# Local attention re-sequenced: projections one batch sooner, scores and what follows one batch later

## The chip, the cores and the metric

The kernel runs on one core of a Trainium2 chip. The metric is the time of one execution on the device, in microseconds (us). The engines are TensorE (PE, with PEld for its weight loads), VectorE (DVE), ScalarE (ACT), GpSimd (POOL) and SyncE (SP), which issues most of the DMAs. Each engine works through its own instructions in the order in which they stand in the program, and engines wait for each other on semaphores.

## The reference

The program is a chain of four blocks on x of 32 batches x 128 tokens x 128 channels, in float32. The change touches the attention of the last block only, a two-layer local transformer. Cut to that:

```python
def _layer(x, wqkv, qs, ksc, wo, lg, lb, w1, b1, w2, b2):      # DEPTH = 2 layers
    h = shift_token(x)                       # half of the channels from the token before
    q, k, v = split(h @ wqkv, 3)             # 8 heads of 64
    q = l2norm(q) * qs
    k = l2norm(k) * ksc
    q, k = rotary_xpos(q, k)
    o = local_attention(q, k, v)             # window of 64, softmax, 128 tokens per batch here
    x = x + o @ wo
    h = shift_token(x)
    h = (h - mean(h)) / sqrt(var(h) + 1e-05) * lg + lb
    a, g = split(h @ w1 + b1, 2)
    return x + (a * gelu(g)) @ w2 + b2

x = x + L0_xattn(ctx, layernorm(x))          # stage a
x = x + L0_ffn(layernorm(x))                 # stage b: routed experts
x = x + L1_xattn(layernorm(x), ctx, ctx)     # stage c
x = x + L1_ffn(layernorm(x))                 # stage d: attention of a layer; stage f: its feed-forward; d, f, d, f
```

## The kernel before

Tokens lie on the 128 partitions, and a batch of 128 tokens is one tile. Stage d is a software pipeline over the 32 batches, run once for each layer. One step i of it is the function body in da_tensor, da_scalar, da_vector and da_pool (one for each engine), and it works on several batches: `it.b(lag)` is batch i - lag, and the code under it is that batch's share of the step. Nothing schedules this work: each engine runs its body in the order of the code, in a hardware loop of four steps per turn from step 8 to 31, and steps 0 to 7 and 32 to 38 are written out. Where stages meet, c_into_d, d_into_f and f_into_d set by hand which step of the old stage stands ahead of which step of the new one.

The share of one batch, in the order of its data, with the line of the profile (before) and the lag in brackets:

- Z: the input LayerNorm, on DVE, in layer 0 only (L1690, lag 0). SP then copies Z, shifted by a token, into d_zx by two DMAs.
- z: PE transposes d_zx (L1610, lag 1), ACT copies the high half of it to d_hTh (L1662), DVE subtracts for the low half d_hTl (L1734; semaphore d_hl).
- Projections: nine matmuls of 512 columns (L459 to L461, the helper `passes`), six for q and k into PSUM slot R[0], three for v into R[1] (lag 2).
- Squares d_sq on ACT (L1637), v copied by ACT (L1645); on DVE the sums d_ss (L1700), d_vv (L1705), and the rotary products d_A (L1706) and d_B (L1708, two instructions), which read the projections in PSUM (lag 2). POOL makes the roots d_r (L1754), adds d_B to d_A (L1756) and scales the keys (L1759).
- Scores: PE transposes d_A (L1567), ACT copies it to d_qT (L1641), PE adds the band and the scores (L1591, L1594); DVE takes the largest of each row (L1717) and makes d_nm (L1721); ACT the eight exponentials d_p (L708) (lag 3).
- PE transposes d_p (L1576), ACT copies d_pT (L1650), PE multiplies by v: PV (L1621) (lag 4).
- DVE divides: d_rc (L1680) and d_on (L1682; semaphore d_div); PE transposes d_on (L1584), ACT copies d_oT (L1654), PE multiplies by the output weights: wo (L1615); DVE adds to Z (L1739; semaphore d_add) (lag 5). SP copies the shifted Z to H2 by two DMAs.
- DVE takes the statistics of H2 for the feed-forward (L1729, L986, L988), POOL their root (L993) (lag 6).

The places in PSUM decide much of the waiting. The transposes of d_p write R[3], which holds the PV result that d_on reads, so they wait for d_div of the batch before; the transposed z, the v projection and the output projection share the two banks of R[1]; the row maxima are put into R[0].

Of the kernel before, what the change touches and what calls it, by code (L numbers as in the profile page):

```python
# [112 lines left out]
def program(nc, out, x_in, ctx_in, mask_in, wq0_in, wkv0_in, wo0_in, nrm0_in, wg_in, w1e_in, w3e_in, w2e_in,  # L113
            l1_in, wqkv_in, qks_in, wol_in, lng_in, w1l_in, b1l_in, w2l_in,
            ident_in, band_in, rot_in, keyi_in, head_in):
    with ExitStack() as ctx:
# [192 lines left out]
        d["r"] = at("d_r", [128, 2, 16])  # L309
# [1222 lines left out]
        def da_tensor(e, l):  # L1532
            t, B = d, NB * l

            def body(it):
# [3 lines left out]
                b = it.b(2)  # L1539
                if b is not None:  # L1540
                    x = [x[:, it.m(2, 2), :] for x in t["hT"]]
                    if first_batch(it, 3):
                        slot_free(e, l, 0)
                        slot_free(e, l, 1)
                    elif past(b - 1):
                        e.wait_ge(S("d_rot"), count(b - 1, 3, 3, base=B))
                        e.wait_ge(S("d_sq"), count(b - 1, base=B))
                    if it.seen(4):
                        e.wait_ge(S("d_max"), nth(it.upto(4, B), 2, 2))
                    e.wait_ge(S("d_hl"), count(b, base=B))  # L1550
                    for h in range(2):
                        mm = passes(e, qk_slot(it)[:, h, :], x, [w[:, 512 * h:512 * h + 512] for w in wqkv[l]])
                    mm.then_inc(S("d_qkp"), 1)
                    if first_batch(it, 2):
                        slot_free(e, l, 3)
                    if it.seen(2):
                        e.wait_ge(S("d_hl"), it.upto(2, B))
                    if it.seen(6):
                        e.wait_ge(S("d_add"), it.upto(6, B))
                    passes(e, v_bank(it), x, [w[:, 1024:1536] for w in wqkv[l]]).then_inc(S("d_vp"), 1)  # L1560
                b = it.b(3)
                if b is not None:
                    if it.seen(4):
                        e.wait_ge(S("d_exp"), it.upto(4, B))
                    e.wait_ge(S("d_key"), count(b, 3, 3, base=B))
                    for c in range(8):
                        mm = e.transpose(R[2][:, c // 4, 128 * (c % 4):128 * (c % 4) + 128],  # L1567
                                         t["A"][:, it.m(3, 2), 128 * c:128 * c + 128], ident[:])
                    mm.then_inc(S("d_qkTp"), 1)
                b = it.b(4)  # L1570
                if b is not None:
                    if it.seen(5):
                        e.wait_ge(S("d_div"), nth(it.upto(5, B), 2, 2))
                    e.wait_ge(S("d_exp"), count(b, base=B))
                    for c in range(8):
                        mm = e.transpose(R[3][:, c // 4, 128 * (c % 4):128 * (c % 4) + 128], t["p"][:, it.m(4, 2), c, :], ident[:])  # L1576
                    mm.then_inc(S("d_PT"), 1)
# [19 lines left out]
                if it.b(5) is not None or it.b(1) is not None:  # L1597
                    if it.seen(3):
                        e.wait_ge(S("d_v"), it.upto(2, B))
                    if it.static:  # L1600
                        if it.seen(3):
                            e.wait_ge(S("d_hl"), it.upto(2, B))
                        if it.seen(6):
                            e.wait_ge(S("d_add"), it.upto(6, B))
                b = it.b(1)
                if b is not None:
                    e.wait_ge(S(f"d_z_{it.m(1, 4)}"), 8 * (b + B) + 32 - 8 * it.m(1, 4))
                    if first_batch(it, 1, 1):
                        slot_free(e, l, 2 + it.i - 1)
                    e.transpose(z_bank(it), t["z"][:, it.m(1, 4), :], ident[:]).then_inc(S("d_zT"), 1)  # L1610
                b = it.b(5)
                if b is not None:
                    e.wait_ge(S("d_oTe"), count(b, base=B))
                    for c in range(4):
                        mm = e.matmul(R[1][:, 0, 0:128], t["oT"][:, c, :], wol[:, l, c, :], start=(c == 0), stop=(c == 3))  # L1615
                    mm.then_inc(S("d_wo"), 1)
                b = it.b(4)
                if b is not None:
                    e.wait_ge(S("d_pT"), count(b, base=B))
                    for h in range(HL):  # L1620
                        mm = e.matmul(R[3][:, h // 4, 65 * (h % 4):65 * (h % 4) + 65], t["pT"][:, 4 * (h % 2) + h // 2, :],  # L1621
                                      t["v1"][:, it.m(4, 4), h, :], start=True, stop=True)
                    mm.then_inc(S("d_PV"), 1)
            return body

        def da_scalar(e, l):
            t, B = d, NB * l

            def body(it):
                b = it.b(2)  # L1630
                if b is not None:
                    e.wait_ge(S("d_qkp"), count(b, base=B))
                    if past(b - 1):
                        e.wait_ge(S("d_rot"), count(b - 1, 1, 3, base=B))
                    elif l > 0:
                        e.wait_ge(S("f_gt"), count(NG - 1, 2, 3))
                    e.activation(t["sq"][:].rearrange("p (a b) -> p a b", a=2), qk_slot(it)[:], ACT.Square).then_inc(S("d_sq"), 1)  # L1637
                b = it.b(3)
                if b is not None:
                    e.wait_ge(S("d_qkTp"), count(b, base=B))  # L1640
                    e.activation(t["qT"][:].rearrange("p (a c) t -> p a (c t)", a=2), R[2][:], ACT.Copy).then_inc(S("d_qkT"), 1)  # L1641
                b = it.b(2)
                if b is not None:
                    e.wait_ge(S("d_vp"), count(b, base=B))
                    e.activation(t["v1"][:, it.m(2, 4), :, 0:DL], v_bank(it).rearrange("p (a b) -> p a b", b=DL), ACT.Copy)\  # L1645
                        .then_inc(S("d_v"), 1)
                b = it.b(4)
                if b is not None:
                    e.wait_ge(S("d_PT"), count(b, base=B))
                    e.activation(t["pT"][:].rearrange("p (a c) t -> p a (c t)", a=2), R[3][:], ACT.Copy).then_inc(S("d_pT"), 1)  # L1650
                b = it.b(5)
                if b is not None:
                    e.wait_ge(S("d_OT"), count(b, base=B))
                    e.activation(t["oT"][:].rearrange("p c t -> p (c t)"), R[1][:, 1, :], ACT.Copy).then_inc(S("d_oTe"), 1)  # L1654
                b = it.b(1)
                if b is not None:
                    e.wait_ge(S("d_zT"), count(b, base=B))
                    if it.b(5) is not None:
                        e.wait_ge(S("d_wo"), count(it.b(5), base=B))

                    m = it.m(1, 2)
                    e.activation(t["hT"][0][:, m, :], z_bank(it), ACT.Copy).then_inc(S("d_hh"), 1)  # L1662
                b = it.b(3)
                if b is not None:
# [436 lines left out]
```

## Time and profile before

| | |
|---|---|
| median of 3 runs | 1675.53 us (1673.87 to 1734.53) |
| the profiled execution | 1675.3 us, its span 1673.5 us |
| busy: PE, DVE, ACT, POOL | 1484.8, 1259.0, 1113.7, 890.5 us |
| mean granted clock of TensorE | 0.972 of full speed |
| layer 0 of stage d | first d_nm at 914.2 us, last addition to Z at 1217.7 us |
| layer 1 of stage d | first d_nm at 1299.15 us, last addition to Z at 1602.5 us |
| chain that ended last, by engine | DVE 41%, PE 25%, ACT 18%, issue 10%, POOL 3% |

The shares of busy time are means over stages with different limits. Stage d takes some 300 us for each layer, and what bounds it is to be read from one turn of its loop. A matmul's end is modelled, so on PE the distance from start to start tells more than the duration.

### The profile page before, as it was taken

How to read it: one execution, taken by the hardware profiler on the slowest of the kernel's cores; microseconds unless marked ns; L12 is line 12 of the kernel's file. 1: busy time of each engine (PE TensorE's matmuls, PEld its weight loads, DVE VectorE, ACT ScalarE, POOL GpSimd, SP SyncE). 2: the span in 40 equal slices, each digit the busy share in tenths (PEclk: the TensorE clock that was granted, in tenths of full speed). 3: DMA queues.
4: the chain of work that ended last, by engine and by line, in shares of the span. 5: the costliest groups of instructions: out<-in, count | busy, mean ns of one | idle time of the engine just before them, and what ended most of it. 6: DMA issues, size and time to landing. Idle time of an engine off the chain costs nothing.

```text
span 1673.5 us, 38825 instructions
## 1 busy us (share of the span) xinstructions
PE 1484.8 (89%) x12380; PEld 1228.1 (73%) x12443; DVE 1259.0 (75%) x3064; ACT 1113.7 (67%) x2630; POOL 890.5 (53%) x789
## 2 busy tenths in 40 slices
PE   4888888888878997999995999999888999999888
PEld 3777777677767876777774888888676788888766
DVE  5888888888846557788874888888665677777766
ACT  4887777677745557787783777777532777777632
POOL 4667777677723104454423777777402677777500
PEclk8999999999989998999997999999999999999999
DMA  9700000000012222000000000000000000000000
GB/s 377 305 2 9 11 10 11 7 17 11 12 40 82 84 72 76 17 19 16 19 8 8 13 16 13 16 13 15 7 10 4 9 16 13 15 13 15 9 18 38
DMA packets 75548, 61.25 MB, mean 37 GB/s; under 512 B 40256, under 2 KB 61120, under 8 KB 74688
## 3 DMA queue, kind: packets, MB, share of 16 engines
q1 hardware_dynamic: 71360, 51.69, 9.6%
q0 software_dynamic: 4096, 8.40, 1.7%
q8 instruction: 50, 0.82, 0.2%
q14 instruction: 42, 0.34, 0.1%
HBM read 21.30 MB, written 30.41 MB: 31 GB/s over the span
## 4 chain that ended last, share of the span: by engine, by line
DVE 41%; PE 25%; ACT 18%; issue 10%; POOL 3%; DVEq 1%; DMA 1%; SPq 0%; ACTq 0%; POOLq 0%
ACT d_p L708 10%; DVE slot L1717 5%; DVE d_ss L1700 5%; DVE d_B L1708 4%; DVE d_A L1706 4%; PE slot L459 4%; ACT d_sq L1637 4%; PE slot L460 3%; PE slot L461 3%; PE slot L1836 3%; PE slot L547 2%; PE slot L1137 2%; DVE c_nm L1379 2%; DVE a_mx L728 2%; PE slot L623 2%
## 5 line engine op out<-in xcount | busy, mean ns | idle before, releaser
L1754 POOL TENSOR_TENSOR d_r<-d_vv,nhalf 128x16 f32<-128x16 f32 x64 | 186.1, 2907 | 211.6 <-DVE d_vv L1705 211.6
L993 POOL TENSOR_TENSOR rs<-mv,nhalf 128x1 f32 (+1 forms) x160 | 93.1, 582 | 267.2 <-DVE mv L988 198.4
L708 ACT ACTIVATE d_p<-slot,d_nm,d_r 128x128 f32<-128x128 f32 x512 | 185.9, 468 | 51.8 <-DVE d_nm L1721 51.7
L708 ACT ACTIVATE a_p<-slot,a_nm,a_rq 128x77 f32<-128x77 f32 x512 | 164.0, 430 | 36.8 <-DVE a_nm L732 36.8
L1700 DVE TENSOR_REDUCE d_ss<-d_sq 128x16 f32<-128x1024 f32 x64 | 78.1, 1220 | 98.9 <-ACT d_sq L1637 98.9
L1756 POOL TENSOR_TENSOR d_A<-d_A,d_B 128x1024 f32<-128x1024 f32 x64 | 151.2, 2363 | 0.0
L708 ACT ACTIVATE c_p<-slot,c_nm 128x77 f32<-128x77 f32 x512 | 117.9, 362 | 15.0 <-DVE c_nm L1379 14.8
L1621 PE MATMUL slot<-d_v,d_pT 128*128 128x65 f32 x1024 | 121.4, 272 | 0.0
L1621 PEld LDWEIGHTS slot<-d_v,d_pT 128*128 128x128 f32 x1024 | 119.6, 192 | 0.0
L1347 ACT ACTIVATE c_pT<-slot 77x1024 f32<-77x1024 f32 x64 | 67.7, 1058 | 44.6 <-PE slot L1271 44.6
L1048 POOL TENSOR_TENSOR a_rq<-a_vvq,nhalf 128x16 f32<-128x16 f32 x32 | 93.3, 2917 | 0.0
L1717 DVE TENSOR_REDUCE slot<-slot 128x8 f32<-128x1024 f32 x64 | 78.9, 1233 | 14.0 <-PE slot L1594 11.1
L1479 POOL DMA_INDIRECT c_yg<-answers,c_gi x64 | 67.0, 1047 | 36.7 <-POOL c_gi L1475 26.3
L1637 ACT ACTIVATE d_sq<-slot 128x1024 f32<-128x1024 f32 x64 | 67.7, 1058 | 25.0 <-PE slot L461 25.0
L1594 PEld LDWEIGHTS slot<-d_qT 64*128 64x128 f32 x1024 | 63.2, 190 | 28.0 <-issue 28.0
L1271 PE MATMUL slot<-ident,c_p 128*77 128x128 f32 x512 | 72.6, 287 | 10.6 <-ACT c_pT L1347 10.4
L1708 DVE TENSOR_TENSOR d_B<-slot,T 128x512 f32<-128x512 f32 x128 | 81.9, 681 | 0.0
L1864 ACT ACTIVATE f_gl<-slot,b1l 128x512 f32<-128x512 f32 (+1 forms) x48 | 32.9, 685 | 73.0 <-PE slot L461 73.0
L1641 ACT ACTIVATE d_qT<-slot 128x1024 f32<-128x1024 f32 x64 | 65.7, 1027 | 19.4 <-PE slot L1567 19.4
L571 PE MATMUL slot<-a_kb,a_qT 128*128 128x154 f32 x512 | 77.5, 294 | 0.8 <-ACT a_pT L667 0.8
L1615 PE MATMUL slot<-wol,d_oT 128*128 128x128 f32 x512 | 74.0, 287 | 4.6 <-ACT d_oT L1654 4.6
L1009 POOL DMA_INDIRECT routed<-r_xn,r_ps x64 | 64.8, 1012 | 24.8 <-issue 15.8
(283 smaller groups left out, 4541.1 us busy)
## 6 DMA issues: line engine op xcount, KB each, us to landing
routed<-zero SPq DMA_DIRECT2D x2, 9216.0 KB, 48.1
b_x<-routed SPq DMA_DIRECT2D x80, 64.0 KB, 1.8
answers<-b_y SPq DMA_DIRECT2D x40, 128.0 KB
X<-in_x SPq DMA_DIRECT2D x2, 1024.0 KB, 8.1
d_zx<-Z SPq DMA_DIRECT2D x64, 32.0 KB
H<-Z SPq DMA_DIRECT2D x64, 32.0 KB
out<-f_o SPq DMA_DIRECT2D x8, 256.0 KB, 2.0
d_zx<-Z SPq DMA_DIRECT2D x64, 31.8 KB
```

What stands on the lines that cost most here:

```text
L571: mm = e.matmul(R[slot][:, k // 2, 2 * SK * (k % 2):2 * SK * (k % 2) + 2 * SK], a["qT"][:, c, :], a["kb"][:, it.m(2, 2), c // 2, :], start ...
L708: i = e.activation(t["p"][:, h, :], R[slot][:, k // nbank, nk * (k % nbank):nk * (k % nbank) + nk], ACT.Exp, bias=t["nm"][:, h:h + 1], sca ...
L993: return e.tensor_tensor(rs[:, bass.ds(b, 1)], mv[:, bass.ds(b, 1), 1:2].rearrange("p a b -> p (a b)"), nhalf[:, 0:1], ALU.pow)
L1048: e.tensor_tensor(a["rq"][:, it.m(1, 2), :], a["vvq"][:], nhalf[:, 0:16], ALU.pow).then_inc(S("a_rq"), 1)
L1615: mm = e.matmul(R[1][:, 0, 0:128], t["oT"][:, c, :], wol[:, l, c, :], start=(c == 0), stop=(c == 3))
L1621: mm = e.matmul(R[3][:, h // 4, 65 * (h % 4):65 * (h % 4) + 65], t["pT"][:, 4 * (h % 2) + h // 2, :], t["v1"][:, it.m(4, 4), h, :], start= ...
L1637: e.activation(t["sq"][:].rearrange("p (a b) -> p a b", a=2), qk_slot(it)[:], ACT.Square).then_inc(S("d_sq"), 1)
L1700: e.tensor_reduce(t["ss"][:, p, :], t["sq"][:].rearrange("p (h d) -> p h d", d=DL), AX.X, ALU.add)\
L1708: i = e.tensor_tensor(Bt[:, :, :, 32 * h:32 * h + 32], qk[:, :, :, 32 - 32 * h:64 - 32 * h], T2[:, l, :, 32 * h:32 * h + 32].unsqueeze(2). ...
L1717: e.tensor_reduce(R[0][:, 0, 0:8], R[2][:].rearrange("p a (j k) -> p a j k", k=128), AX.X, ALU.max, negate=True)\
L1754: e.tensor_tensor(t["r"][:, p, :], t["vv"][:, p, :], nhalf[:, 0:16], ALU.pow).then_inc(S("d_key"), 1)
L1756: e.tensor_tensor(t["A"][:, p, :], t["A"][:, p, :], t["B"][:, p, :], ALU.add).then_inc(S("d_key"), 1)
```

## The change

The batch lags are changed: z and the projections of a batch stand in the same step (lag 1), the squares and the copy of v with them; the rotary products stay at lag 2; scores and exponentials go from 3 to 4, PV from 4 to 5, division, output projection and the addition to Z from 5 to 6, the statistics from 6 to 7. Within a step the order on each engine is new:

- PE: transposes of d_A, of d_p, of z; scores; transposes of d_on; nine projections; PV; wo.
- ACT: d_qT, d_hTh, d_pT, d_oT, exponentials, d_sq, d_v.
- DVE: Z's LayerNorm, d_rc, d_on, d_A, d_B, d_hTl, row maxima, d_nm, d_ss, d_vv, statistics, addition to Z.
- POOL: d_A plus d_B, then the root d_r, then the scaled keys.

The transposed z, the transposed d_on and wo now share the second bank of R[1]; the row maxima go into its first bank, which the v projection fills; d_r has four buffers in place of two. Which instructions a batch needs, and their shapes, stay as they were.

```diff
 # da_tensor, one step
-    b = it.b(2)     # projections: wait d_rot 3 and d_sq of b-1, d_max, d_hl; passes ...
-    b = it.b(3)     # transposes of d_A
-    b = it.b(4)     # transposes of d_p
-    b = it.b(5)     # transposes of d_on
-    b = it.b(3)     # band and scores
-    b = it.b(1)     # transpose of z
-    b = it.b(5)     # wo
-    b = it.b(4)     # PV
+    b = it.b(4)     # transposes of d_A
+    b = it.b(5)     # transposes of d_p
+        if it.seen(6):
+            e.wait_ge(S("d_div"), nth(it.upto(6, B), 2, 2))
+    b = it.b(1)     # transpose of z
+    b = it.b(4)     # band and scores
+    b = it.b(6)     # transposes of d_on
+            if it.seen(1):
+                e.wait_ge(S("d_hl"), it.upto(1, B))
+            e.wait_ge(S("d_div"), count(b, 2, 2, base=B))
+    b = it.b(1)     # projections
+            elif past(b - 1):
+                e.wait_ge(S("d_rot"), count(b - 1, 1, 3, base=B))
+            e.wait_ge(S("d_hl"), count(b, base=B))
...
+            if it.seen(4):
+                e.wait_ge(S("d_max"), nth(it.upto(4, B), 2, 2))
+            passes(e, v_bank(it), x, [w[:, 1024:1536] for w in wqkv[l]]).then_inc(S("d_vp"), 1)
+    b = it.b(5)     # PV
+    b = it.b(6)     # wo
+            e.wait_ge(S("d_oTe"), count(b, base=B))
+                mm = e.matmul(R[1][:, 1, 0:128], t["oT"][:, c, :], wol[:, l, c, :], start=(c == 0), stop=(c == 3))
 # da_vector, one step
-    b = it.b(5)     # d_rc, d_on
     b = it.b(0)     # Z (layer 0)
+    b = it.b(6)     # d_rc, d_on
+            e.wait_ge(S("d_PV"), count(b, base=B))
     b = it.b(2)
-            # d_ss, d_vv, d_A, d_B
+            # d_A, d_B
+    b = it.b(1)     # d_hTl
-    b = it.b(3)     # row maxima into R[0], d_nm
-    b6 = it.b(6)    # statistics
-    b = it.b(1)     # d_hTl
-    b5 = it.b(5)    # addition to Z
-            # rest of the statistics
+    b = it.b(4)     # row maxima into R[1], d_nm
+    b = it.b(2)     # d_ss, d_vv
+    b6 = it.b(7)    # statistics, all of them
+    b5 = it.b(6)    # addition to Z
+            e.wait_ge(S("d_wo"), count(b5, base=B))
+            e.tensor_tensor(rows(Z, b5), rows(Z, b5), R[1][:, 1:2, 0:128], ALU.add).then_inc(S("d_add"), 1)
 # c_into_d
             step(NB, 4, d, 0)
             step(NB, 4, d, 1)
             step(NB, 4, c, NB + 4)
-            step(NB, 4, d, 2)
             step(NB, 4, c, NB + 5)
             step(NB, 4, c, NB + 6)
+            step(NB, 4, d, 2)
 # d_into_f
+            step(NB, 4, d, NB + 4)
             if split:
                 step(NG, 2, f, 1, [0], 1)
-                step(NB, 4, d, NB + 4)
+                step(NB, 4, d, NB + 5)
                 step(NG, 2, f, 1, [1, 2], 1)
...
-            step(NB, 4, d, NB + 5)
             step(NB, 4, d, NB + 6)
```

In this diff the lines with a comment stand for the code under that lag; the others are lines of the program.

On DVE, in the loop of layer 0, where one step ends and the next begins (before; `[waits ...]` names the semaphores, ISA and REGISTER_ALU are the sequencer's own):

```order
L1734 TENSOR_TENSOR d_hTl<-slot,d_hTh 128x128 [waits d_hh]
L1739 ISA [waits d_wo]
L1739 TENSOR_TENSOR Z<-Z,slot 128x128
L984 REGISTER_ALU
L986 BN_AGGR agg<-st 128x2 [waits ac_bn]
L988 ISA [waits ac_ag]
L988 TENSOR_TENSOR mv<-agg,eps 128x2
L1680 RECIPROCAL d_rc<-slot 128x8 [waits d_PV]
L1681 ISA
L1682 TENSOR_TENSOR d_on<-slot,d_rc 128x512 [waits d_div]
L1690 ISA x2
L1690 TENSOR_SCALAR Z<-X,mv,rs 128x128
```

The same place now:

```order
L988 TENSOR_TENSOR mv<-agg,eps 128x2
L1731 ISA [waits d_wo]
L1731 TENSOR_TENSOR Z<-Z,slot 128x128
L1670 ISA x2
L1670 TENSOR_SCALAR Z<-X,mv,rs 128x128
L1677 RECIPROCAL d_rc<-slot 128x8 [waits d_PV]
L1678 ISA
L1679 TENSOR_TENSOR d_on<-slot,d_rc 128x512 [waits d_div]
L1689 TENSOR_TENSOR d_A<-slot,T_121 128x1024 [waits d_qkTp,d_sq]
L1691 TENSOR_TENSOR d_B<-slot,T_122 128x16x32 x2
L1699 TENSOR_TENSOR d_hTl<-slot,d_hTh 128x128 [waits d_hh]
```

The addition to Z, which waits for wo, now stands directly ahead of Z's LayerNorm, the division, the rotary products and d_hTl.

On PE, in the same loop, from the transposes of d_A to wo (before; behind wo come PV, L1621, and the nine projections, L459 to L461):

```order
L1567 MATMUL slot<-ident,d_A 128x128 [waits d_key,d_exp]
L1567 MATMUL slot<-ident,d_A 128x128 x7
L1576 MATMUL slot<-ident,d_p 128x128 [waits d_exp,d_div]
L1576 MATMUL slot<-ident,d_p 128x128 x7
L1584 MATMUL slot<-ident,d_on 128x128 [waits d_div,d_oTe]
L1584 MATMUL slot<-ident,d_on 128x128 x3
L1591 MATMUL slot<-bandb,identb 128x512 [waits d_qkT]
L1591 MATMUL slot<-bandb,identb 128x512
L1594 MATMUL slot<-d_qT 128x128 x8
L1607 ISA [waits d_v]
L1610 MATMUL slot<-ident,d_zx 128x128 [waits d_z_0]
L1615 MATMUL slot<-wol,d_oT 128x128 [waits d_oTe]
```

Now, from the end of one step into the next:

```order
L1607 MATMUL slot<-d_v_201,d_pT 128x65 x7
L1614 MATMUL slot<-wol,d_oT 128x128 [waits d_oTe]
L1614 MATMUL slot<-wol,d_oT 128x128 x3
L1541 REGISTER_ALU [waits d_exp]
L1543 MATMUL slot<-ident,d_A 128x128 [waits d_key]
L1543 MATMUL slot<-ident,d_A 128x128 x7
L1552 MATMUL slot<-ident,d_p 128x128 [waits d_exp,d_div]
L1552 MATMUL slot<-ident,d_p 128x128 x7
L1562 ISA [waits d_add]
L1563 MATMUL slot<-ident,d_zx 128x128 [waits d_z_1]
L1569 MATMUL slot<-bandb,identb 128x512 [waits d_qkT]
```

wo is now the last of a step, with only the transposes of d_A between it and the transposes of d_p, which wait for the division.

On PE, where stage c (c_p, c_pT) runs out and layer 0 begins (before):

```order
L1610 MATMUL slot<-ident,d_zx 128x128 [waits d_z_0,ac_expa,d_con,split]
L1271 MATMUL slot<-ident,c_p 77x128 [waits ac_expa,ac_pTb]
L1271 MATMUL slot<-ident,c_p 77x128 x7
L1271 MATMUL slot<-ident,c_p 77x128 [waits ac_expb,ac_pTa]
L1271 MATMUL slot<-ident,c_p 77x128 x7
```

Now:

```order
L1563 MATMUL slot<-ident,d_zx 128x128 [waits ac_expa,d_z_0,d_con,split]
L459 MATMUL slot<-wqkv0h,d_hTl 128x512 [waits d_hl]
L460 MATMUL slot<-wqkv0l,d_hTh 128x512
L461 MATMUL slot<-wqkv0h,d_hTh 128x512
L459 MATMUL slot<-wqkv0h,d_hTl 128x512
L460 MATMUL slot<-wqkv0l,d_hTh 128x512
L461 MATMUL slot<-wqkv0h,d_hTh 128x512
L459 MATMUL slot<-wqkv0h,d_hTl 128x512 [waits ac_expb]
L460 MATMUL slot<-wqkv0l,d_hTh 128x512
L461 MATMUL slot<-wqkv0h,d_hTh 128x512
L1271 MATMUL slot<-ident,c_p 77x128 [waits ac_expa,ac_pTb]
```

The projections of batch 0 now stand ahead of the last transposes of stage c.

## Rows read from the trace of the kernel before

**Rows 1.** One line, L1721 (d_nm), in the loop of layer 0, then of layer 1.

```profile
L1721 DVE TENSOR_TENSOR d_nm<-slot,d_r x28: 166/166/167, 932.7 to 1182.1; 128x8 f32<-128x8 f32 x28
...
L1721 DVE TENSOR_TENSOR d_nm<-slot,d_r x27: 166/167/167, 1327.3 to 1567.4; 128x8 f32<-128x8 f32 x27
```

**Rows 2.** The chain of waits, 1000 to 1060 us, shares by line.

```profile
by line: ACT d_p L708 27.8%; DVE d_ss L1700 14.4%; DVE d_A L1706 13.1%; DVE slot L1717 12.4%; DVE d_B L1708 12.2%; ACT d_sq L1637 11.3%; issue 4.6%; DVE d_vv L1705 2.0%; DVE d_nm L1721 1.8%; DVEq L1704 0.3%; DVEq L1699 0.2%; ACTq L84 0.1%
```

**Rows 3.** Timeline of PE, one step in layer 0: start us, duration us, line.

```profile
1053.68 0.50 PE L459 MATMUL slot<-wqkv0h,d_hTl 128*128 128x512 f32 x1
...
1056.00 1.09 PE L1567 MATMUL slot<-ident,d_A 128*128 128x128 f32 x8
1056.93 1.04 PE L1576 MATMUL slot<-ident,d_p 128*128 128x128 f32 x8
1057.80 0.60 PE L1584 MATMUL slot<-ident,d_on 128*128 128x128 f32 x4
...
1058.77 1.16 PE L1594 MATMUL slot<-d_qT 64*128 64x128 f32 x16
1059.86 0.33 PE L1610 MATMUL slot<-ident,d_zx 128*128 128x128 f32 x1
1060.10 1.16 PE L1615 MATMUL slot<-wol,d_oT 128*128 128x128 f32 x8
1061.10 1.90 PE L1621 MATMUL slot<-d_v,d_pT 128*128 128x65 f32 x16
1062.88 0.50 PE L459 MATMUL slot<-wqkv0h,d_hTl 128*128 128x512 f32 x1
```

**Rows 4.** Timeline of DVE, the same step.

```profile
1053.55 0.28 DVE L1739 TENSOR_TENSOR Z<-Z,slot 128x128 f32 x1
...
1054.47 0.20 DVE L1680 RECIPROCAL d_rc<-slot 128x8 f32<-128x8 f32 x1
1054.71 0.69 DVE L1682 TENSOR_TENSOR d_on<-slot,d_rc 128x512 f32<-128x512 f32 x1
1055.31 0.43 DVE L1690 TENSOR_SCALAR Z<-X,mv,rs  x1
1056.97 1.22 DVE L1700 TENSOR_REDUCE d_ss<-d_sq 128x16 f32<-128x1024 f32 x1 [1.23 <-ACT d_sq L1637]
...
1058.31 1.22 DVE L1706 TENSOR_TENSOR d_A<-slot,T 128x1024 f32<-128x1024 f32 x1
...
1060.76 1.23 DVE L1717 TENSOR_REDUCE slot<-slot 128x8 f32<-128x1024 f32 x1
```

**Rows 5.** Timeline of all engines at the end of layer 0: four hand-offs.

```profile
1197.89 0.69 DVE L1682 TENSOR_TENSOR d_on<-slot,d_rc 128x512 f32<-128x512 f32 x1
1198.64 1.97 PE L1576 MATMUL slot<-ident,d_p 128*128 128x128 f32 x8 [2.06 <-DVE d_on L1682]
...
1211.01 1.13 PE L1615 MATMUL slot<-wol,d_oT 128*128 128x128 f32 x8 [1.26 <-ACT d_oT L1654]
...
1212.18 0.29 DVE L1739 TENSOR_TENSOR Z<-Z,slot 128x128 f32<-128x128 f32 x1 [2.12 <-PE slot L1615]
```

**Rows 6.** Timeline where layer 0 begins.

```profile
886.16 0.45 PE L1610 MATMUL slot<-ident,d_zx 128*128 128x128 f32 x1 [7.59 <-DMA d_zx<-Z]
886.40 1.91 PE L1271 MATMUL slot<-ident,c_p 128*77 128x128 f32 x8
...
904.76 0.79 PE L459 MATMUL slot<-wqkv0h,d_hTl 128*128 128x512 f32 x1 [4.35 <-DVE X L1439]
...
908.77 1.30 PE L1567 MATMUL slot<-ident,d_A 128*128 128x128 f32 x8
```

**Rows 7.** Windows: stretch, length, busy us of PE, PEld, DVE, ACT, POOL, PEclk, DMA, GB/s.

```profile
100.00:450.00 350.00, 301.51 (x2312) 251.40 (x2312) 305.37 (x788) 266.90 (x582) 247.28 (x246) 1.00 0.03 10
885.00:899.00 14.00, 10.53 (x89) 8.97 (x90) 2.03 (x5) 2.32 (x3) 0.00 (x0) 0.50 0.02 4
960.00:1180.00 220.00, 218.20 (x1693) 184.97 (x1715) 179.53 (x358) 168.06 (x335) 161.56 (x96) 1.00 0.06 14
```

More of the change, by code:

```diff
@@ L1538, in body @@
                     e.wait_ge(S("d_con"), 7)
-                b = it.b(2)
+                b = it.b(4)
                 if b is not None:
[L1541 to L1560, printed above, removed]
-                b = it.b(3)
-                if b is not None:
-                    if it.seen(4):
-                        e.wait_ge(S("d_exp"), it.upto(4, B))
+                    if it.seen(5):
+                        e.wait_ge(S("d_exp"), it.upto(5, B))
                     e.wait_ge(S("d_key"), count(b, 3, 3, base=B))
@@ L1567, in body @@
                         mm = e.transpose(R[2][:, c // 4, 128 * (c % 4):128 * (c % 4) + 128],
-                                         t["A"][:, it.m(3, 2), 128 * c:128 * c + 128], ident[:])
+                                         t["A"][:, it.m(4, 2), 128 * c:128 * c + 128], ident[:])
                     mm.then_inc(S("d_qkTp"), 1)
-                b = it.b(4)
[L1571 to L1577, printed above, removed]
                 b = it.b(5)
@@ L1596, in body @@
                     mm.then_inc(S("d_S"), 1)
[L1597 to L1604, printed above, removed]
+                b = it.b(6)
+                if b is not None:
+                    if it.seen(7):
+                        e.wait_ge(S("d_add"), it.upto(7, B))
+                    if it.seen(1):
+                        e.wait_ge(S("d_hl"), it.upto(1, B))
+                    e.wait_ge(S("d_div"), count(b, 2, 2, base=B))
+                    for c in range(4):
+                        mm = e.transpose(R[1][:, 1, 128 * c:128 * c + 128], t["on"][:, it.m(6, 2), 128 * c:128 * c + 128], ident[:])
+                    mm.then_inc(S("d_OT"), 1)
@@ L1621, in body @@
                         mm = e.matmul(R[3][:, h // 4, 65 * (h % 4):65 * (h % 4) + 65], t["pT"][:, 4 * (h % 2) + h // 2, :],
-                                      t["v1"][:, it.m(4, 4), h, :], start=True, stop=True)
+                                      t["v1"][:, it.m(5, 4), h, :], start=True, stop=True)
                     mm.then_inc(S("d_PV"), 1)
+                b = it.b(6)
+                if b is not None:
+                    e.wait_ge(S("d_oTe"), count(b, base=B))
+                    for c in range(4):
+                        mm = e.matmul(R[1][:, 1, 0:128], t["oT"][:, c, :], wol[:, l, c, :], start=(c == 0), stop=(c == 3))
+                    mm.then_inc(S("d_wo"), 1)
             return body
```

197 lines of the change are left out of this document (100 added, 97 removed).

## The prediction, made before the change was run

> **What bounds the kernel now.** I read first the distance between steps, since stage d repeats itself: d_nm is written once for each batch, and its first and last start divided by the number of steps between them give 249.4/27 = 9.24 us a step in layer 0 and 240.1/26 = 9.23 us in layer 1 [rows 1]. About 52 such steps are 480 of the 1673.5 us of the span, and the change touches nothing outside stage d and its borders. Then the chain of waits over 60 us of the loop, some six and a half steps: it names only ScalarE and VectorE, in the ring exponentials, d_sq, d_ss, d_vv, d_A, d_B, row maxima, d_nm, exponentials [rows 2]. So a step lasts as long as this ring takes. But the window shows TensorE busy for 218.2 of 220 us at full clock [rows 7], and the starts on PE lie in one row without a hole of note: 1053.68 to 1062.88 is 9.20 us [rows 3]. The ring is the bound by a hair; TensorE's own instructions are the next one, hardly shorter. VectorE is busy for 179.5 of 220 us and has the time to spare, as its idle 1.23 us before d_ss shows [rows 4, 7].
>
> **What the ring's end can give.** In the new order d_ss no longer stands between the exponentials and the row maxima: d_A and d_B of a step use squares made at the end of the step before, and the maxima come before d_ss. The old ring is cut. What it can give is bounded by TensorE. A step's work there, from start to start [rows 3]: transposes of d_A 0.93, of d_p 0.87, of d_on with the two band matmuls 0.97, scores 1.09, z 0.24, wo 1.00, PV 1.78, and the projections, which show 2.32 with a short wait for the exponentials in it; twice as long a row at half clock shows 4.01 (904.76 to 908.77) [rows 6], so 2.0 is the lower end, and I take 2.2. That is 9.08 us. The whole gain to be had is 0.16 us a step, 8 us in 52 steps, if nothing new is waited for.
>
> **What is new.** VectorE's addition to Z waits for wo. Before, wo stood ahead of PV and the projections, and the addition had its result long before it was needed. Now wo is the last of a step on TensorE and the addition the last of the step on VectorE, and behind it in VectorE's queue stand, at the top of the next step, Z's LayerNorm (layer 0 only), d_rc, d_on, d_A, d_B and d_hTl. TensorE waits for two of these: the transposes of d_p overwrite what d_on reads, so they wait for d_on, and the transposes of d_on wait for d_hTl. Moving PV ahead of wo doesn't help d_on, which is still behind the addition. This closes a ring through both engines, and I sum it from the start of wo to the start of the next wo.
>
> From wo's first matmul to the addition, where VectorE stood waiting for it: 1212.18 - 1211.01 = 1.17 [rows 5]. The addition 0.28, LayerNorm 0.43, from d_rc to d_on 0.24, d_on 0.69 [rows 4]. From the end of d_on to the transposes of d_p, which stood waiting: 1198.64 - 1198.58 = 0.06 [rows 5]. Together 2.87. On TensorE then, all in one queue [rows 3]: transposes of d_p 0.87, z 0.24, band, scores and transposes of d_on 0.97 + 1.09, projections 2.2, PV 1.78: 7.15. The ring takes 10.02 us in layer 0. In layer 1 there is no LayerNorm: 9.59 us. In the meantime TensorE does the rest of wo and the transposes of d_A (1.00 + 0.93) and then stands still for about 0.9 us a step, 0.5 in layer 1.
>
> The second way round is as long: 1.17, addition, LayerNorm, d_rc and d_on as above, then d_A and d_B 2.45 (1058.31 to 1060.76), d_hTl 0.28 like the addition, 0.06 to TensorE [rows 4, 5], transposes of d_on 0.44 (half of the eight of d_p), projections 2.2, PV 1.78 [rows 3]: 10.02. So a quicker d_on alone would change nothing.
>
> These sums have two sides. Instructions on VectorE that don't need each other start some 0.09 us before the one ahead has ended (LayerNorm at 1055.31, d_on until 1055.40) [rows 4], twice in layer 0, and weights of TensorE loaded ahead may save 0.2: 9.64 and 9.30 at the low end. The loop's code has register instructions ahead of the addition and the LayerNorm, which now lie in the ring, and a branch every fourth step; no row shows them by themselves. As the start of d_on lies 0.04 behind the end of d_rc in the same code, I give them between 0 and 0.25 a step: 10.27 and 9.84 at the high end. The two corrections pull against each other, so I keep the sums.
>
> **The steps that pay.** The ring exists once an addition to Z precedes, from step 7 on. Layer 0 pays 10.02 - 9.24 = 0.78 us on 25 steps, 19.5 us. Layer 1 pays 9.59 - 9.24 = 0.35 us on 26 steps, and layer 0 the same on step 32, which has no LayerNorm: 9.5 us. Together 29 us (low end 25 x 0.40 + 27 x 0.06 = 12, high end 25 x 1.03 + 27 x 0.60 = 42).
>
> **The borders.** Into layer 0 the nine projections of batch 0 now precede stage c's last transposes on TensorE, which came right behind z at 886.40 at half clock [rows 6, 7]: the 4.01 us of rows 6 are added to the end of stage c. Scores come a step later, but steps 0 to 5 lack wo and run shorter than 9.24, and the projections that moved forward are not to be done later. At the end of a layer one more step runs out, with steps 33 to 35 free of projections (2.2 us each) against step 34 before. I take +3 us for both layers. Nothing excludes a gain: before, TensorE idled 4.35 us at 904.76 [rows 6], and such holes may fill. Bounds: -4 and +10.
>
> **Moved at no price.** d_r is now made behind d_A plus d_B, but the keys are wanted two steps later, and d_r has four buffers. SP sends H2's two copies behind the addition and then those of the next Z; the transposes of z want theirs a whole step later, and the statistics stand at the end of VectorE's step. Were that cover lost, PE would wait for a DMA at z, as it did for up to 7.59 us at 886.16 [rows 6]. The v projection waits for the step's row maxima, since they lie in its bank: maxima start when the scores end and d_nm follows 1.27 us later [rows 4], while transposes of d_on and six projections lie between on TensorE (0.44 + 1.5): met by some 0.3 us, and if the maxima slip by more, v slips with them. ScalarE's step, 168 of 220 us busy [rows 7], has no row in the new ring.
>
> **Forecast.** 29 + 3 = 32 us more than the profiled execution, which took 1675.3 us and stands at the median of 1675.5: 1707 us, 1.9% slower. 2% (33.5 us) is about what a measurement of this kernel can tell from no change, so the forecast sits just inside that line. Its own bounds are 12 - 4 = +8, 1683, and 42 + 10 = +52, 1727. I give this ring 0.86, somewhat more of it below 2% than above.
>
> **Rival one: not slower, TensorE's own work.** The ring is harmless if VectorE comes to the addition later than wo's result, so that nothing waits there. Then a step is 9.08 us: 1675 - 8 + 3 = 1670. The point from which it decides: behind d_hTl VectorE has maxima, d_nm, d_ss, d_vv and the statistics, about 1.27 + 0.2 + 1.25 + 0.2 + 1.0 = 3.9 us; TensorE from d_hTl to wo's result has 0.44 + 2.2 + 1.78 + 1.17 = 5.6 us [rows 3 to 5]. By these rows VectorE waits 1.7 us, so this needs an error of that size: 0.09. Even here 2% faster (1642) is out of reach of TensorE's 9.08 us.
>
> **Rival two: the clock of TensorE.** A still stand of 0.9 us in each step is new in a loop that had none. Half clock, 1.2 GHz, was granted at 885 to 899 us [rows 7], behind 7.59 us in which PE waited for a DMA [rows 6]. But from 100 to 450 us PE was busy for only 301.5 of 350 us, in a loop with waits of this kind, and ran at full clock, 1.00 [rows 7]; the new loop has 9.1 of 10 us busy. Against that row stands the Trainium skill, "TensorE: Matmul & The Clock Gate", section "A second HAM failure mode: psum-queue depth-cycling": a kernel whose TensorE paused briefly between groups of matmuls in each iteration went back and forth between the two clocks. The trace of this kernel does not agree, by the row just named. If it happened here for an eighth of the loop, 7.15 us of each step's ring would take twice as long there: 52 x 7.15 / 8 = 46 us more, 1753. I give it 0.05.
>
> **Chances.** Faster by over 2%: 0.02. Within 2%: rival one and a little more than half of the forecast, 0.54. Slower by over 2%: the rest of the forecast and rival two, 0.44. The range for 8 in 10 is the forecast's own, 1683 to 1727; below it lies rival one, above it rival two.
>
> **What would show it.** d_nm 10.0 us apart in layer 0 and 9.6 in layer 1; the chain of waits runs through wo, the addition to Z, d_on, the transposes of d_p, the projections and PV, with no d_ss and no exponentials in it; VectorE idle before the addition for some 1.7 us a step, put down to wo; PE idle before the transposes of d_p, put down to d_on; clock 1.00 in both loops. Steps of 9.1 us would make the first rival right. Wrong above all would be the forecast if VectorE were not held at the addition, or if layer 1 paid as much as layer 0.

## The result, and the profile after

The changed kernel takes 1706.33 us (median of 8 runs, 1703.01 to 1706.74), the kernel before beside it 1676.07: a ratio of 1.0178, with a 95% interval of 1.0166 to 1.0189. It is slower by 30 us, 1.8%, against the forecast of 1707. The profiled execution took 1710.3 us, 4 us above that median, its span 1708.5, against 1675.3 and 1673.5 before.

d_nm of the changed kernel (L1710 now) answers to [rows 1]: in layer 0 from batch 2, in layer 1 from batch 3, to batch 28 (the first is batch 0).

```profile
L1710 DVE TENSOR_TENSOR d_nm<-slot,d_r x27: 166/166/167, 942.0 to 1199.6; 128x8 f32<-128x8 f32 x27
...
L1710 DVE TENSOR_TENSOR d_nm<-slot,d_r x26: 166/167/167, 1356.9 to 1593.2; 128x8 f32<-128x8 f32 x26
```

Layer 0 has 257.6/26 = 9.91 us a step (9.92 over the 25 steps from batch 3 to 28), layer 1 236.3/25 = 9.45. The forecast had 10.02 and 9.59; before, both had 9.24 or a hair less. The chain of waits, 1000 to 1060 us, is another one than in [rows 2]:

```profile
by line: PE slot L1607 17.3%; PE slot L1552 10.9%; PE slot L1572 10.9%; PE slot L1614 9.6%; PE slot L459 7.3%; DVE d_on L1679 7.0%; PE slot L461 6.9%; PE slot L460 6.9%; PE slot L1583 6.8%; issue 5.0%; PE slot L1569 3.8%; DVE Z L1670 2.2%; 
```

No exponentials, no d_ss, no maxima, nor are there any among the smaller pieces of this chain: PV (L1607), wo (L1614), LayerNorm (L1670), d_on (L1679), the transposes of d_p (L1552), band and scores (L1569, L1572), projections. The ring can be followed row by row. PE first, one step and the start of the next in layer 0, start and duration in us, answering to [rows 3]:

```profile
983.68 1.11 PE L1614 MATMUL slot<-wol,d_oT 128*128 128x128 f32 x8
984.63 1.04 PE L1543 MATMUL slot<-ident,d_A 128*128 128x128 f32 x8
986.50 1.09 PE L1552 MATMUL slot<-ident,d_p 128*128 128x128 f32 x8 [0.83 <-DVE d_on L1679]
987.43 0.27 PE L1563 MATMUL slot<-ident,d_zx 128*128 128x128 f32 x1
...
989.57 0.48 PE L459 MATMUL slot<-wqkv0h,d_hTl 128*128 128x512 f32 x1
...
991.71 1.89 PE L1607 MATMUL slot<-d_v,d_pT 128*128 128x65 f32 x16
993.44 1.11 PE L1614 MATMUL slot<-wol,d_oT 128*128 128x128 f32 x8
...
997.13 1.09 PE L1552 MATMUL slot<-ident,d_p 128*128 128x128 f32 x8 [1.71 <-DVE d_on L1679]
```

DVE in the same stretch, answering to [rows 4]:

```profile
984.95 0.29 DVE L1731 TENSOR_TENSOR Z<-Z,slot 128x128 f32 x1 [1.66 <-PE slot L1614]
985.26 0.35 DVE L1670 TENSOR_SCALAR Z<-X,mv,rs  x1
985.52 0.20 DVE L1677 RECIPROCAL d_rc<-slot 128x8 f32<-128x8 f32 x1
985.75 0.69 DVE L1679 TENSOR_TENSOR d_on<-slot,d_rc 128x512 f32<-128x512 f32 x1
...
994.71 0.29 DVE L1731 TENSOR_TENSOR Z<-Z,slot 128x128 f32 x1 [1.29 <-PE slot L1614]
995.40 0.83 DVE L1670 TENSOR_SCALAR Z<-X,mv,rs  x1 [0.41 <-issue]
996.15 0.20 DVE L1677 RECIPROCAL d_rc<-slot 128x8 f32<-128x8 f32 x1
```

From wo at 983.68 to the addition 1.27 us, to the end of the wait on PE another 1.55, and from the transposes of d_p at 986.50 to the next wo at 993.44 6.94: 9.76 us. So three of four steps last 9.77 us. The fourth, in which the loop turns, lasts 10.63: there the LayerNorm starts 0.69 us behind the addition's start in place of 0.31, and takes 0.83 us in place of 0.35. In layer 1 the steps are 9.42 us and 9.6 at the turn.

The time ahead of layer 0 differs by 4.2 us between the two profiled runs (first z at 890.35 and 886.16). The first six kernels below, whose order up to that z differs from the changed kernel's at most in the LayerNorm's place on VectorE, have it at 883 to 886 us, so this is no part of the change. The rest, between the same events of both traces:

| stretch | before | after | difference |
|---|---|---|---|
| layer 0, first z to first d_nm | 28.0 us | 34.6 us | +6.6 |
| layer 0, d_nm of batch 0 to 3 | 27.7 | 26.5 | -1.2 |
| layer 0, batch 3 to 28 | 230.9 | 248.1 | +17.2 |
| layer 0, batch 28 to its last addition to Z | 44.8 | 43.8 | -1.1 |
| between the layers | 60.7 | 60.8 | +0.1 |
| layer 1, first z to first d_nm | 20.8 | 26.5 | +5.7 |
| layer 1, batch 0 to 3 | 28.1 | 26.3 | -1.8 |
| layer 1, batch 3 to 28 | 230.9 | 236.3 | +5.5 |
| layer 1, batch 28 to the end of the span | 115.3 | 115.2 | -0.1 |

The loops pay 22.7 us, the borders 8.2. The windows, 220 us of each layer's loop (columns as in [rows 7]), show the clock at 1.00 and PE busy for 196 and 207 us, where it was 218:

```profile
960.00:1180.00 220.00, 196.28 (x1568) 171.49 (x1590) 163.94 (x331) 157.01 (x309) 151.77 (x89) 1.00 0.06 13
1340.00:1560.00 220.00, 206.91 (x1657) 181.03 (x1679) 160.61 (x322) 167.25 (x331) 159.27 (x91) 1.00 0.06 13
```

### The profile page after: what moved, and what is told of

Its sections match the earlier page's. It is cut to its first block, busy times and chain, and to the rows that moved or that the text cites. A ratio compares the mean times of both kernels' runs of the same rounds, so it can differ in the third digit from the quotient of the medians.

```text
span 1708.5 us, 38825 instructions
## 1 busy us (share of the span) xinstructions
PE 1481.3 (87%) x12380; PEld 1235.2 (72%) x12443; DVE 1246.4 (73%) x3064; ACT 1120.6 (66%) x2630; POOL 891.7 (52%) x789
## 4 chain that ended last, share of the span: by engine, by line
PE 52%; DVE 28%; issue 10%; ACT 5%; POOL 3%; DVEq 1%; DMA 1%; SPq 0%; POOLq 0%; ACTq 0%
PE slot L459 6%; PE slot L1607 6%; PE slot L461 5%; PE slot L460 5%; PE slot L1572 4%; PE slot L1552 4%; PE slot L1614 3%; PE slot L547 3%; PE slot L1826 3%; DVE d_on L1679 2%; PE slot L1583 2%; DVE c_nm L1379 2%; PE slot L1137 2%; DVE a_mx L728 2%; PE slot L623 2%
## 5 line engine op out<-in xcount | busy, mean ns | idle before, releaser
L1607 PEld LDWEIGHTS slot<-d_v,d_pT 128*128 128x128 f32 x1024 | 123.5, 191 | 6.4 <-ACT d_pT L1633 1.8
L1607 PE MATMUL slot<-d_v,d_pT 128*128 128x65 f32 x1024 | 121.4, 272 | 1.4 <-ACT d_pT L1633 1.4
L1552 PE MATMUL slot<-ident,d_p 128*128 128x128 f32 x512 | 70.4, 281 | 45.5 <-DVE d_on L1679 45.5
L1552 PEld LDWEIGHTS slot<-ident,d_p 128*128 128x128 f32 x512 | 55.8, 142 | 59.2 <-DVE d_on L1679 59.2
L1347 ACT ACTIVATE c_pT<-slot 77x1024 f32<-77x1024 f32 x64 | 67.8, 1060 | 41.5 <-PE slot L1271 41.5
L1689 DVE TENSOR_TENSOR d_A<-slot,T 128x1024 f32<-128x1024 f32 x64 | 77.8, 1216 | 16.1 <-PE slot L1543 12.7
L1731 DVE TENSOR_TENSOR Z<-Z,slot 128x128 f32 (+1 forms) x64 | 18.4, 287 | 93.1 <-PE slot L1614 93.1
L1479 POOL DMA_INDIRECT c_yg<-answers,c_gi x64 | 65.0, 1016 | 36.7 <-POOL c_gi L1475 26.3
L1637 ACT ACTIVATE d_oT<-slot 128x512 f32<-128x512 f32 x64 | 38.3, 599 | 68.6 <-PE slot L1583 68.6
L1572 PEld LDWEIGHTS slot<-d_qT 64*128 64x128 f32 x1024 | 63.0, 190 | 27.9 <-issue 27.9
```

The source lines that it names most:

```text
L1572: mm = e.matmul(R[2][:, h % 2, 128 * (h // 2):128 * (h // 2) + 128], t["qT"][o:o + DL, h // 2, :], t["qT"][o:o + DL, 4 + h // 2, :], start ...
```

## The experiments

The theory is the forecast's: two rings through wo and the addition to Z, one over d_on, one over d_A, d_B and d_hTl, with the LayerNorm in both. The rivals: that any place on VectorE is as bad, that TensorE's own instructions set the step, that the borders are long for their own reasons. Each kernel below is the changed one with the edit shown; the kernel before, beside them on the same chip, took 1676.8 us for the first four and 1677.1 for the last four.

**LayerNorm behind the division.** It leaves the ring over d_on, and stays in the other.

```diff
 # da_vector, one step
-    b = it.b(0)     # Z's LayerNorm
     b = it.b(6)     # d_rc, d_on
+    b = it.b(0)     # Z's LayerNorm
     b = it.b(2)     # d_A, d_B
```

> One part undone: on VectorE the input LayerNorm stands behind the division again (addition to Z, d_rc, d_on, LayerNorm, d_A, d_B, d_hTl). Theory: two rings of equal length run through the addition to Z, one by d_on and the transposes of d_p, one by d_A, d_B and d_hTl; the LayerNorm stays in the second, so a step of layer 0 shrinks by at most 0.15 us (the gap between the end of d_hTl, 988.97, and the transposes of d_on, 989.16, in the trace of the changed kernel): 1702 to 1706 us. Rival: the ring by d_on alone holds the loop; then a step of layer 0 falls to that of layer 1, 9.92 to 9.45: 25 x 0.47 = 12 us less, 1694 us.

1699.95 us, a ratio of 1.0124 (1.0092 to 1.0155) to the kernel before. Layer 1, which has no LayerNorm, keeps its 9.45 us a step; layer 0 falls from 9.92 to 9.65: its ordinary steps from 9.77 us to between 9.57 and 9.68, the turn from 10.63 to between 9.81 and 9.88. The theory had 1702 to 1706 us and the rival 1694: the result lies between them. So the ring over d_on was the longer of the two, in ordinary steps by 0.1 to 0.2 us. Of the 0.8 us at the turn, 0.5 are the LayerNorm itself, which there takes 0.34 us in place of 0.83 (the next experiment shows what lengthens it); they say nothing of the two rings.

**LayerNorm behind the low half.** It leaves both rings.

```diff
 # da_vector, one step
-    b = it.b(0)     # Z's LayerNorm
     b = it.b(6)     # d_rc, d_on
     b = it.b(2)     # d_A, d_B
     b = it.b(1)     # d_hTl
+    b = it.b(0)     # Z's LayerNorm
     b = it.b(4)     # row maxima, d_nm
```

> The input LayerNorm stands behind d_hTl on VectorE, ahead of the row maxima. Theory: it is out of both rings, and a step of layer 0 becomes one of layer 1, 9.92 to about 9.45 us: 1694 us, layer 1 as it was. Rival: what costs time is not in VectorE's queue ahead of d_on and d_hTl but in TensorE's own order; then nothing moves, 1706 us.

1762.51 us, a ratio of 1.0492 (1.0454 to 1.053): layer 0 takes 11.58 us a step, layer 1 its 9.45. Neither expectation was right. One step on DVE, and POOL beside it, in two timelines of this kernel:

```profile
1014.00 0.28 DVE L1691 TENSOR_TENSOR d_hTl<-slot,d_hTh 128x128 fp32r<-128x128 f32 x1
1014.19 2.43 DVE L1699 TENSOR_SCALAR Z<-X,mv,rs  x1
1016.54 1.22 DVE L1706 TENSOR_REDUCE slot<-slot 128x8 f32<-128x1024 f32 x1
```

```profile
1014.16 2.38 POOL L1742 TENSOR_TENSOR d_A<-d_A,d_B 128x1024 f32<-128x1024 f32 x1 [1.73 <-DVE d_B L1683]
```

The LayerNorm, 0.35 us alone, lasts 2.43 us, to 0.08 us behind the end of POOL's addition that started 0.03 us ahead of it. Row maxima and d_nm stand behind it, and the v projection waits for d_nm, about 1.5 us in each step. That gives steps of 11.1 to 11.5 us. Five of the 25 steps last longer, 12.6 to 13.7 us: in these the granted clock falls to half for some us. TensorE had stood still twice in each step before, about 0.5 to 0.8 us ahead of the transposes of d_p and 1.5 ahead of the v projection. One such fall, two rows of PE and a window around them (columns as in [rows 7]):

```profile
1018.82 2.91 PE L1607 MATMUL slot<-d_v,d_pT 128*128 128x65 f32 x16
1021.52 2.02 PE L1614 MATMUL slot<-wol,d_oT 128*128 128x128 f32 x8
```

```profile
1018.80:1025.00 6.20, 6.20 (x33) 6.16 (x32) 2.20 (x8) 3.61 (x9) 4.47 (x3) 0.55 0.02 5
```

In the steps at full clock PV takes 1.89 us and wo 1.11. The five long steps are some 10 of the 41 us by which these 25 steps exceed the changed kernel's.

What lengthened the LayerNorm here also lengthens it at the turn of the changed kernel: there POOL's product on d_A (L1749) runs from 995.11 to 996.15 us, and the LayerNorm that starts at 995.40 ends at 996.23.

**The output projection ahead of PV.** As in the kernel before; the rest of the change stays.

```diff
 # da_tensor, one step
-    b = it.b(5)     # PV
-    b = it.b(6)     # wo
+    b = it.b(6)     # wo
+    b = it.b(5)     # PV
```

> One part undone: on TensorE wo stands ahead of PV again. Theory: the addition to Z and the LayerNorm are done while TensorE works on PV; what is left is the ring PV, d_rc, d_on, transposes of d_p, z, scores, transposes of d_on, projections, wo, PV: about 2.9 us from the start of PV to the transposes of d_p and 6.2 to 6.4 from there to PV, 9.1 to 9.3 us in both layers: 1677 to 1684 us. Rival: the addition is still the last of VectorE's step and holds d_on whatever stands ahead of it on TensorE: 1700 to 1706 us.

1672.1 us, a ratio of 0.9965 (0.9944 to 0.9986). Both layers have 9.03 us a step, all alike, the turn too; that is less than the theory had (9.1 to 9.3 us, 1677 to 1684), and the rival is excluded. DVE of this kernel, one step:

```profile
994.77 0.29 DVE L1731 TENSOR_TENSOR Z<-Z,slot 128x128 f32 x1
995.07 0.35 DVE L1670 TENSOR_SCALAR Z<-X,mv,rs  x1
996.10 0.21 DVE L1677 RECIPROCAL d_rc<-slot 128x8 f32<-128x8 f32 x1 [0.68 <-PE slot L1613]
```

The addition no longer waits; addition and LayerNorm are done while d_rc waits for PV. The ring is broken by the order of two pieces of code on TensorE, and what the step then takes is nearly TensorE's own work: the transposes of d_p wait for d_on for at most 0.4 us.

**Division ahead of the addition.** d_rc and d_on for the batch whose PV was just computed, at the end of VectorE's step; PV stays ahead of wo.

```diff
 # da_vector, one step
-    b = it.b(6)     # d_rc, d_on, at the top of the step
...
+    b = it.b(5)     # d_rc, d_on
     b5 = it.b(6)    # addition to Z
```

> The division (d_rc, d_on) of a batch is made one step sooner, at the end of the step on VectorE, ahead of the addition to Z; all else as in the changed kernel, PV ahead of wo too. Theory: d_on no longer waits for wo, the ring by d_on is gone, and the ring by d_hTl loses d_rc and d_on (0.84 us): 9.1 us at most in layer 0. TensorE's own work bounds, 8.85 to 9.1 us a step in both layers: 1662 to 1675 us. Rival: the waits for the bank that z, the transposes of d_on and wo share, or the LayerNorm first in the step, hold TensorE as well: 1690 us or more.

1681.84 us, a ratio of 1.0025 (1.0005 to 1.0044), between the theory (1675 at most) and the rival (1690 or more). Layer 1 falls to 9.06 us, where TensorE's work lies; layer 0 only to 9.50. Here d_rc and d_on (0.24 and 0.69 us) stand in neither ring. In layer 0, where the rival named the LayerNorm among other things, it now meets POOL's product on d_A in almost every step; minimum, median and maximum in ns, of this kernel and, in the second fence, of the one with wo ahead of PV:

```profile
L1670 DVE TENSOR_SCALAR Z<-X,mv,rs x23: 554/1087/1125, 960.6 to 1169.9; - x23
```

```profile
L1670 DVE TENSOR_SCALAR Z<-X,mv,rs x22: 345/346/349, 968.0 to 1157.5; - x22
```

**LayerNorm behind d_vv.** Where POOL makes the root d_r, beside which the LayerNorm took 0.35 us in the third kernel.

```diff
 # da_vector, one step
-    b = it.b(0)     # Z's LayerNorm, at the top of the step
...
     b = it.b(2)     # d_ss, d_vv
+    b = it.b(0)     # Z's LayerNorm
     b6 = it.b(7)    # statistics
```

> The changed kernel, with the LayerNorm of Z placed behind d_vv on VectorE, far from both rings and where POOL makes the root d_r. Theory (in layer 0 the LayerNorm lengthens the ring of wo and the addition, and it is long only where it meets POOL's additions and products on d_A): the LayerNorm falls to 0.35 us in every step, layer 0 takes the 9.45 us a step of layer 1, so 25 x (9.92 - 9.45) = 12 us less than 1706, 1694, and the turn of the loop shows no step of 10.6 us. First rival (any place behind the addition's top is as bad, since VectorE's whole queue is the ring): 1700 to 1706. Second rival (the copies of Z into d_zx now leave too late, and PE waits for a DMA at z): a step over 9.9 us, PE's wait at z put down to the DMA, 1706 or more.

1708.37 us, a ratio of 1.0191 (1.0164 to 1.0217): as slow as the changed kernel, with 9.89 us a step in layer 0 and 9.45 in layer 1. The LayerNorm does fall to 0.35 us in every step, and the turn is no longer than the other steps, but the second rival was right. The LayerNorm's group and the chain of waits (1000 to 1060 us) of this kernel:

```profile
L1718 DVE TENSOR_SCALAR Z<-X,mv,rs x22: 345/346/350, 962.8 to 1170.9; - x22
```

```profile
by line: DMA d_zx<-Z 30.8%; DVE slot L1698 12.4%; PE slot L1572 11.1%; DVE d_ss L1706 10.2%; issue 6.1%; SPq L1775 4.8%; PE slot L1569 3.8%; PE slot L1563 3.1%; DVE Z L1718 3.0%; PE slot L1607 2.9%; PE slot L1552 1.8%; PE slot L1614 1.6%; D
```

A third ring has closed: LayerNorm, the copies of Z into d_zx, the transpose of z (L1563), and, behind it in TensorE's queue, band and scores, then row maxima, d_ss, d_vv, LayerNorm. The copy alone is 3.7 us of it. At the top of the step the LayerNorm gives that copy a whole step.

**Division ahead of the addition, and LayerNorm behind d_vv.** Both edits above.

> The division ahead of the addition (the fourth experiment, 1681.8, steps of 9.50 us in layer 0 and 9.06 in layer 1), and besides the LayerNorm behind d_vv. Theory (what was left in layer 0 there was the LayerNorm of 1.0 to 1.1 us, held by POOL's product on d_A, ahead of d_hTl): layer 0 falls to 9.06 us a step too, 25 x 0.44 = 11 us less, 1671. Rival (the 0.44 us come from another thing in layer 0, such as the copies of Z): the steps stay at 9.50, 1682.

1697.35 us, a ratio of 1.0126 (1.0097 to 1.0155): layer 1 keeps 9.06 us a step, layer 0 rises from 9.50 to 9.89, the same as in the kernel above. The expectation failed for the reason just shown, and the run doesn't tell what layer 0 would take with a short LayerNorm at the top. That the 0.44 us are the LayerNorm's is read from its duration above, and from layer 1 without it, not from a run of its own.

**Stage c first.** wo ahead of PV, and at the border into layer 0 a step of stage c ahead of z and the projections of batch 0.

```diff
 # c_into_d
             step(NB, 4, d, 0)
-            step(NB, 4, d, 1)
             step(NB, 4, c, NB + 4)
+            step(NB, 4, d, 1)
             step(NB, 4, c, NB + 5)
             step(NB, 4, c, NB + 6)
```

> The output projection ahead of PV (the third experiment, 1672.1), and besides the last step but two of stage c ahead of z and the projections of batch 0, as it stood ahead of them before. Theory (the +6.6 us of the border into layer 0 come from the nine projections at half clock that stand ahead of stage c's last transposes): the border of 34.0 us falls by 4 to 6 us, 1667. Rival (the border is long because scores come a step later, wherever stage c's transposes stand): 34 us stay, 1672.

1660.0 us (1658.4 to 1662.92), a ratio of 0.9906 (0.9878 to 0.9935): 12 us less than with wo ahead of PV alone (measured on another chip, where the kernel before took 0.3 us less), more than expected, and faster than the kernel before. Loops as there, 9.03 us. In the profile the border from the first z to the first d_nm is 26.75 us in place of 34.04, so the border itself gives 7.3 us; the two profiles also differ by 1.9 us ahead of it and 1.1 us elsewhere. PE at the border, first of the changed kernel, then of this one:

```profile
882.40 0.49 PE L1333 MATMUL slot<-l,c_oT 128*128 128x128 f32 x2
890.35 0.45 PE L1563 MATMUL slot<-ident,d_zx 128*128 128x128 f32 x1 [7.46 <-DMA d_zx<-Z]
891.49 0.79 PE L459 MATMUL slot<-wqkv0h,d_hTl 128*128 128x512 f32 x1 [0.69 <-DVE d_hTl L1699]
...
895.49 1.45 PE L1271 MATMUL slot<-ident,c_p 128*77 128x128 f32 x8
...
909.29 0.77 PE L459 MATMUL slot<-wqkv0h,d_hTl 128*128 128x512 f32 x1 [4.22 <-DVE d_hTl L1699]
```

```profile
876.22 1.04 PE L1271 MATMUL slot<-ident,c_p 128*77 128x128 f32 x8
...
882.55 0.49 PE L1333 MATMUL slot<-l,c_oT 128*128 128x128 f32 x2
883.78 0.30 PE L1563 MATMUL slot<-ident,d_zx 128*128 128x128 f32 x1 [0.74 <-DMA d_zx<-Z]
886.03 0.80 PE L459 MATMUL slot<-wqkv0h,d_hTl 128*128 128x512 f32 x1 [1.95 <-DVE d_hTl L1699]
```

The wait of 7.46 us for Z's copy, which was there before the change too [rows 6], is now filled with one step of stage c, 876.22 to 883.04 us, which in the changed kernel begins behind the projections, at 895.49.

**Both borders.** As above, and at the border into layer 1 the last step of the feed-forward ahead of z.

```diff
 # f_into_d
             step(NB, 4, d, 0)
-            step(NB, 4, d, 1)
             step(NG, 2, f, NG + 1)
+            step(NB, 4, d, 1)
             step(NB, 4, d, 2)
```

> The seventh kernel, and besides at the border into layer 1 the last step of the feed-forward ahead of z and the projections of batch 0. Theory (there too the projections of batch 0 stand ahead of work that is late): the border into layer 1, 24.9 us against 20.8 before the change, falls by some 4 us, so 4 us less than the seventh kernel, 1663. Rival (there TensorE waits for Z's copies anyway, so the projections cost nothing and the feed-forward's last step ahead only delays z): the same as the seventh kernel or up to 3 us more, 1667 to 1670.

1661.65 us, a ratio of 0.9912 (0.9881 to 0.9943): no difference from the seventh kernel. The first z of layer 1 comes 3.9 us later behind the last addition of layer 0 (64.39 us against 60.47), and the first d_nm 3.9 us sooner behind that z (19.96 against 23.85). The rival was right.

## Why the prediction was right

**What bounds a step** was read rightly at both ends. The old ring had little to give: with the new one broken, steps take 9.03 us (TensorE's own 9.08 in the forecast), 0.2 less than before.

**The new ring** is shown three ways: by its rows, by its end when wo stands ahead of PV, and by its end in layer 1 when the division stands ahead of the addition. Its terms against the rows of after: wo to the addition 1.27 us (1.17), addition to d_on's end on PE 1.55 (1.70, with a LayerNorm of 0.43), TensorE from the transposes of d_p to wo 6.94 (7.15): 9.76 (10.02). Two things pull the other way, both at the turn of the loop: 0.4 us ahead of the LayerNorm, for which the forecast had up to 0.25 a step, and 0.5 us by which POOL lengthens the LayerNorm, which the forecast didn't have. Over the 25 steps, five of them turns, the mean is 9.92 us (10.02). That weights loaded ahead save 0.2 us, as the forecast's low end had it, no run shows by itself. The two loops pay 22.7 us, counted over 25 steps of each layer, where 29 were expected for 25 and 27.

**The two rings of the same length** were not that. With d_on quicker alone, the forecast said, nothing would change; the first experiment gained 0.27 us a step in layer 0. A part of that comes from the turns, where the LayerNorm itself got shorter; the ordinary steps, 0.1 to 0.2 us shorter, show that the ring over d_on was the longer one.

**The borders** are the term that was mis-sized: +8.2 us, not +3, though within its bounds of -4 and +10. The named mechanism is there: nine projections at half the clock ahead of stage c's transposes, 891.49 to 895.49 = 4.00 us (4.01). But the steps without wo gave back only 1.2 us in layer 0 and 1.8 in layer 1, and the border into layer 1, for which the forecast had nothing, is 5.7 us longer, with no stage c there. Up to 3.4 us of that go with TensorE's clock in the profiled execution. The layer 1 of the first experiment is the changed kernel's, instruction by instruction; the stretch from its first z to its first d_nm takes 23.0 us at a mean granted clock of 0.93, that of the changed kernel 26.5 at 0.74 (the changed kernel first, columns as in [rows 7]):

```profile
1304.13:1330.61 26.48, 18.55 (x87) 14.42 (x86) 15.12 (x20) 8.15 (x13) 14.17 (x7) 0.74 0.03 8
```

```profile
1293.79:1316.83 23.04, 15.30 (x88) 11.76 (x86) 15.63 (x20) 8.03 (x13) 13.21 (x7) 0.93 0.04 9
```

The second and the fifth experiment, with the same layer 1, have 26.5 us at 0.74 and 23.8 at 0.86; the kernel before has 20.8 at 0.84. The two to three us that are left go with a third set of nine projections ahead of the first scores (at 1305.42, 1313.84 and 1320.60 us; before there were two, at 1282.24 and 1289.14), which no run tests by itself. The last experiment only excludes that the feed-forward's last step is late behind the projections. That the loops came out 6 us short and the borders 5 us long, a part of it by the clock, is why 1707 was met so closely: the ring was foreseen, so close a number was luck.

**The rivals.** TensorE's own 9.08 us would have been the bound if VectorE were not held at the addition; it was held for 1.3 to 1.7 us in each step of layer 0 (1.7 forecast). The clock stayed at 1.00 through both loops, with TensorE standing still for 0.8 to 1.7 us in every step of layer 0. The alternation between clocks that the Trainium skill tells of ("TensorE: Matmul & The Clock Gate", "A second HAM failure mode: psum-queue depth-cycling") is not in the loops of this trace. It is in the loop of layer 0 of the second experiment, where five steps had the clock at half for some us: this rival was wrong for the changed kernel, but one edit away.

**Moved at no price.** Z's copies were called covered as long as they have a step; the fifth experiment took that cover away, and they became the bound.

## What to carry to other kernels

In a pipeline whose engines run fixed queues, the place of an instruction says less than the ring it closes: sum the hand-offs from a late result on one engine (wo), through everything queued behind its reader on the next (the addition to Z), back to the first engine. When such a ring is found, the cheapest cut is often the order of two neighbours on the engine that feeds it: here wo ahead of PV took the whole loss of the loops away, while moving the reader's neighbours on VectorE met other waits. And a hole at a stage's border, here 7.5 us behind a DMA, is worth looking at by itself: filling it gave 7.3 us, while the shorter steps of two whole layers, 0.2 us each, gave some 10.

## What the hardware showed that was not expected

A tensor_scalar on VectorE from SBUF to SBUF (the LayerNorm, 128x128) that takes 0.35 us was held by a tensor_tensor on POOL that had started ahead of it, to some 0.08 us behind the end of that one: 2.43 us beside the 2.38 us addition on d_A, 0.83 and up to 1.12 us beside the 1.04 us product. Not every instruction of VectorE was held beside the same work: d_A, which reads PSUM, kept its 1.21 us at 1045.57 in the fifth kernel while POOL's product ran from 1045.13 to 1046.17, and the sums d_ss their 1.21 us at 990.62 in the changed kernel while POOL's addition ran from 988.85 to 991.24. Beside the root d_r on POOL (2.9 us, 128x16) the LayerNorm kept its 0.35 us.

The Trainium skill, "SBUF — State Buffer", section "Who interferes with whom", says that VectorE and GpSimd share a pair of ports as an exclusive lock, that tensor_scalar can be among the instructions which take it, and that the later one blocks fully. The trace agrees as far as the addition and the product go; the root d_r did not hold the LayerNorm here.
